# Statistics of x two steps sooner, one W1 load ahead of a store, and the first slot rows loaded at the end of the attention stage

## The diff under test

In the attention stage, VectorE's statistics of row i + 3 of x go from step 9, behind the statistics of x2, to step 7, ahead of row maximum 8 (to step 5 in the iterations before row 0). SyncE issues the load of W1 for expert 4 at the start of iteration 15, not after the store of x2, the load of x and the second half of m; its two splits on ScalarE go one step later. The buffers of the slot rows are held from the start, and their first three loads are issued by SyncE at the end of the attention block, not at the start of the expert block. The steps of the tile numbering change places, with one buffer fewer.

```diff
+ROW_RING = 4
...
+def fetch_rows(sp, io, keep, t):
+
+    row = sp.value_load(keep["tile_row"][0:1, t:t + 1], min_val=0, max_val=EXPERTS * REGION - P)
+    sp.dma_start(keep["rows"][t % ROW_RING][:], io["rows"][bass.ds(row, P), :]
+                 ).then_inc(keep["fetched"][t % ROW_RING], 16)
...
-               (15, 2): (2, 0), (15, 4): (2, 1), (15, 6): (3, 0), (15, 8): (3, 1), (15, 11): (4, 0), (15, 13): (4, 1),
+               (15, 2): (2, 0), (15, 4): (2, 1), (15, 6): (3, 0), (15, 8): (3, 1), (15, 12): (4, 0), (15, 14): (4, 1),
...
-            if i == BATCH:
-                sp.wait_ge(s["scoresT_filled"], HEADS * (BATCH - 1))
-                load_w1(5)
+            if i in (BATCH - 1, BATCH):
+                sp.wait_ge(s["scoresT_filled"], HEADS * (i - 1))
+                load_w1(i - BATCH + 5)
...
-            if i == BATCH - 1:
-                sp.wait_ge(s["scoresT_filled"], HEADS * (BATCH - 2))
-                load_w1(4)
...
         sp.wait_ge(s["x2_stored"], 16 * BATCH)
+        sp.wait_ge(s["tiles_set"], 2)
         sp.wait_ge(s["padded"], 16 * EXPERTS)
         for p in range(2):
             for half in range(2):
                 sp.wait_ge(placed[p][half], PLACE_DMAS * (BATCH // 4))
+        for t in range(ROW_RING - 1):
+            fetch_rows(sp, io, keep, t)
...
+                if step == (7 if i >= 0 else 5) and active(i + LEAD + 1):
+                    ln1_stats(i + LEAD + 1)
                 if step == 8 and active(i - 2):
...
-                if step == 9 and active(i + LEAD + 1):
-                    ln1_stats(i + LEAD + 1)
...
-        for t in range(RING - 1):
-            fetch(t)
         sp.dma_start(wo_raw[:], io["WoT"].rearrange("(c p) n -> p c n", p=P)).then_inc(s["wo_in"], 16)
         sp.dma_start(keep["bo2"][:], io["bo2"].partition_broadcast(P)).then_inc(s["bo_in"], 16)
         for t in TILES:
             if t + RING - 1 < SLOT_TILES:
-                fetch(t + RING - 1)
+                past(sp, s["xT_filled"], t - 1)
+                fetch_rows(sp, io, keep, t + RING - 1)
```

More of the change, by code:

```diff
@@ L781, in _ @@
         tri = sb("tri", [P, E, E])
-        owner, owned = (sb(n, [P, SLOT_TILES, E - 1]) for n in ("owner", "owned"))
+        owner = sb("owner", [P, SLOT_TILES, E - 1])
         tile_of, column = sb("tile_of", [P, SLOT_TILES]), sb("column", [P, SLOT_TILES])
@@ L811, in number_tiles @@
             then(ts(room[:], tiles[:], -1.0, float(REGION // P), ALU.mult, ALU.add))
-            then(tt(owned[:], owner[:], by_tile(room[:, 0:E - 1]), ALU.mult))
-            then(red(column[:], owned[:], AX.X, ALU.add))
+            then(red(tile_of[:], owner[:], AX.X, ALU.add))
+            nc.vector.tensor_copy(keep["tile_expert"][:], tile_of[:]).then_inc(s["tiles_set"], 1)
+            then(tt(owner[:], owner[:], by_tile(room[:, 0:E - 1]), ALU.mult))
+            then(red(column[:], owner[:], AX.X, ALU.add))
             then(tt(column[:], column[:], numbers, ALU.add))
@@ L818, in number_tiles @@
             then(ts(column[:], column[:], float(P), last_row[:], ALU.mult, ALU.min))
-            then(red(tile_of[:], owner[:], AX.X, ALU.add))
             nc.vector.tensor_copy(keep["tile_row"][:], column[:]).then_inc(s["tiles_set"], 1)
-            nc.vector.tensor_copy(keep["tile_expert"][:], tile_of[:]).then_inc(s["tiles_set"], 1)
         def row_max(i, h):
@@ L1023, in sem @@
         return ctx.enter_context(nc.semaphore(name))
-    RING = 4
+    RING = ROW_RING
     ident, w1 = keep["ident"], keep["w1"]
     b1, tile_expert = keep["b1"], keep["tile_expert"]
-    rows = [sb(f"rows{p}", [P, D]) for p in range(RING)]
+    rows, fetched = keep["rows"], keep["fetched"]
     xT_hi = [sb(f"e_xT_hi{p}", [P, KC, P], F32R) for p in range(2)]
@@ L1043, in expert_program @@
         "sig_done up_done g_done wo_in wo_hi_done bo_in combine_step").split()}
-    gathered = [sem(f"e_gathered{p}") for p in range(RING)]
     stored = keep["hidden_stored"]
@@ L1094, in transpose_x @@
         def transpose_x(t):
-            landed(pe, gathered, t)
+            landed(pe, fetched, t)
             past(pe, s["xT_lo_done"], t - 2)
@@ L1355, in build @@
                 "dest": hold("dest", [P, 2, NT]), "before": hold("before", [P, EXPERTS]),
+                "rows": [hold(f"rows{p}", [P, D]) for p in range(ROW_RING)],
+                "fetched": [ctx.enter_context(nc.semaphore(f"fetched{p}")) for p in range(ROW_RING)],
                 "tile_row": hold("tile_row", [P, SLOT_TILES], I32),
```

## The program it belongs to

```python
def reference(x, ctx_1024, ...):            # x, ctx: 16 x 256 x 256, float32
    # attention: 16 heads of 16, keys and values from ctx
    x = x + (softmax(q @ k.T * 0.25) @ v) @ Wo + bo     # q = layernorm(x) @ Wq + bq, per head
    # expert layer: 8 experts, each token goes to its best two
    y = layernorm(x)
    gates = softmax(y @ Wg.T); top two, renormalised -> comb
    for e in range(8):
        a, b = split(y @ W1[e].T + b1[e])
        out = out + ((a * sigmoid(b)) @ Wo.T + bo) * comb[..., e:e+1]
    return x + out
```

## Baseline

| what | before |
| --- | --- |
| time, median of 3 runs | 828.11 us (827.12 to 830.87) |
| the profiled execution: its own time, its span | 834.57 us, 832.8 us |
| PE, DVE, ACT, POOL busy | 82%, 69%, 44%, 31% of the span |
| mean granted clock of TensorE | 0.895 |
| 60 to 400 us (steady attention): PE, DVE, ACT, POOL busy of 340 us | 305.15, 259.73, 203.71, 124.05; clock 0.94; DMA 0.71 |
| 400 to 425 us: PE busy, clock | 19.25 of 25 us, 0.70 |
| 425 to 500 us (end of attention): PE busy, clock | 38.20 of 75 us, 0.55 |
| 500 to 745 us (expert stage): PE busy, clock | 222.56 of 245 us, 0.95 |
| TensorE idle ahead of the q projection's first matmuls (all rows) | 35.1 us, ended by xT_lo of VectorE |

### Profiler output for the unedited kernel

The page is one execution under the profiler, slowest core; times in us unless marked ns, Lnnn a source line. Parts: engine busy times, 40 slices in busy tenths (PEclk is TensorE's granted clock), DMA queues, the critical chain, the costliest instruction groups (busy, mean ns, idle before and its releaser), DMA issues. The chain is left out here.

```text
span 832.8 us, 16430 instructions
## 1 busy us (share of the span) xinstructions
PE 687.0 (82%) x4902; PEld 520.9 (63%) x4902; DVE 577.1 (69%) x1270; ACT 365.4 (44%) x703; POOL 254.7 (31%) x529
## 2 busy tenths in 40 slices
PE   1489998698898888998977315999999999948887
PEld 1476666576676666666545314777777777738776
DVE  4265777588878878778653444777777777737776
ACT  2125656456757656566544202333333333315443
POOL 3120133323445543343352670000000000047773
PEclk9866999899999999999656556999999999968999
DMA  4776766768877776767243643333333333369995
GB/s 121 105 116 98 127 103 156 131 112 140 153 127 129 134 116 136 137 120 141 115 127 123 269 149 90 121 125 123 133 127 128 126 131 130 119 194 278 294 303 180
DMA packets 90500, 120.51 MB, mean 145 GB/s; under 512 B 11264, under 2 KB 73008, under 8 KB 90288
## 3 DMA queue, kind: packets, MB, share of 16 engines
q1 hardware_dynamic: 82224, 94.30, 47.9%
q0 software_dynamic: 8192, 25.17, 10.2%
HBM read 57.51 MB, written 36.44 MB: 113 GB/s over the span
## 5 line engine op out<-in xcount | busy, mean ns | idle before, releaser
L828 DVE TENSOR_REDUCE neg_max<-scores 128x2 f32<-128x512 f32 x256 | 174.6, 688 | 86.8 <-PE scores L489 83.7
L567 ACT ACTIVATE probs<-scoresT 128x512 f32<-128x512 f32 x256 | 151.1, 600 | 140.8 <-PE scoresT L484 140.2
L1258 POOL DMA_INDIRECT pair<-hidden_rows,slot_idx x64 | 65.2, 1019 | 256.7 <-DMA hidden_rows<-g 237.5
L484 PE MATMUL scoresT<-q_stack,k_stack 49*128 49x256 f32 x512 | 122.8, 341 | 11.1 <-DVE neg_max L828 5.6
L489 PE MATMUL scores<-k_stack,q_stack 48*128 48x256 f32 x512 | 122.9, 341 | 1.5 <-DVE neg_max L828 1.3
L484 PEld LDWEIGHTS scoresT<-q_stack,k_stack 49*128 49x128 f32 x512 | 80.1, 203 | 54.5 <-issue 30.4
L1118 ACT ACTIVATE e_xT_hi<-xT_ps 128x256 fp32r<-128x256 f32 x71 | 27.4, 386 | 147.1 <-PE xT_ps L1098 147.1
L985 POOL TENSOR_TENSOR x_res<-x_again,bo_all 128x512 f32<-128x512 f32 x16 | 21.4, 1337 | 217.2 <-DMA x_again<-in_x 217.2
L489 PEld LDWEIGHTS scores<-k_stack,q_stack 48*128 48x128 f32 x512 | 79.6, 202 | 3.8 <-DVE neg_max L828 3.0
L501 PE MATMUL quads_out<-probs,values 128*32 128x256 f32 x1024 | 75.3, 416 | 0.9 <-ACT probs L567 0.9
L1179 DVE TENSOR_TENSOR up<-ha_ps,b_all 128x512 f32<-128x512 f32 x71 | 49.1, 692 | 34.3 <-PE ha_ps L1091 34.3
(11 more groups left out here) (172 smaller groups left out, 1561.4 us busy)
## 6 DMA issues: line engine op xcount, KB each, us to landing
hidden_rows<-g SPq DMA_DIRECT2D x71, 256.0 KB, 2.0
rows<-slot_rows SPq DMA_DIRECT2D x71, 128.0 KB, 2.0
k_stack<-k_hi SPq DMA_DIRECT2D x64, 128.0 KB
q_stack<-q_hi SPq DMA_DIRECT2D x64, 128.0 KB, 4.3
w<-in_W1T SPq DMA_DIRECT2D x8, 1024.0 KB, 5.2
x_rows<-in_x SPq DMA_DIRECT2D x16, 256.0 KB, 5.3
ctxT<-in_ctxT SPq DMA_DIRECT2D x16, 256.0 KB, 5.4
k_stack<-k_lo SPq DMA_DIRECT2D x32, 128.0 KB
```

The lines of the kernel that those rows point to most:

```text
L484: return nc.tensor.matmul(st[:, h % 2, t * TOK:(t + 1) * TOK], stacked(ks, b, h, M_ROW + 1)[:, t * P:(t + 1) * P], stacked(qs, b, h, M_ROW ...
L567: nc.scalar.activation(probs[:, h % 8, :], st[:, h % 2, :], ACT.Exp).then_inc(s["exp_done"], 1)
L828: nc.vector.tensor_reduce(neg_max[:, :, col:col + 1], mx[:, h % 2, :].rearrange("p (t k) -> p t k", t=QT), AX.X, ALU.max, negate=True).the ...
L1258: nc.gpsimd.indirect_dma_start(out=pair[t % RING][k][:], out_offset=None, in_=io["hidden"], in_offset=bass.IndirectOffsetOnAxis(ap=keep["s ...
```

## Expected

TensorE was taken to set the attention stage's pace, waiting each row on VectorE's xT_lo; 10 + 3 - 4 + 2.6 gave about plus 11 us, taken as 8: 836 us, range 818 to 848.

## Timing with the edit

Change in run time: +3.7%.

The changed kernel takes 860.7 us (median of 4 runs) where the kernel before takes 829.49 us beside it: a ratio of 1.0374, with a 95% interval of 1.0332 to 1.0415. That is 31 us slower. The prediction had the way right and the size wrong: 8 us, with a range that ended at 848 us. The profiled execution after took 859.92 us itself.

A forecast was written before the change was run, and what follows sets the result against it.

The forecast's parts named there:

- the load comes too late: Attention stage, step 7: x lands 5.3 us after its issue, at about 296.8, and in-order VectorE stands until then.
- xT_lo comes 1 us later in a row, 10 us in all: Attention stage, step 10: xT_lo starts at about 301.2, not 300.13, in 13 batch rows; counted 0.8 each, plus 10 us.
- TensorE's clock: Attention stage, opposite case: x lands by 294, TensorE's stand gets too short for its clock to fall, 810 us; faster 0.22.
- the row whose load sits behind W1's first loads: Attention stage: the one batch row whose load of x is held up behind W1's first loads costs 3 us more.
- W1 of expert 4: Load issued some 14 us sooner, so ScalarE's stand of 4.35 us before its first split goes: minus 4 us.
- plus 2.6 us for the first slot rows: End of the attention stage: SyncE's three issues, 2.61 us, now lie before the end everything waits for; no gain.

## Review

### Why the prediction had the way right and the size wrong

**The main cause.** The move of the statistics of x from step 9 to step 7 makes the kernel slower, because x has not landed at step 7. VectorE works through its list in order, so it stands in front of row maximum 8 and of the x2 addition until the load is there: 52.7 us from 60 to 400 us, where it stood for 4.5 us before. Eleven rows of the attention stage took 299.5 us and not 267.4 us. The move alone, on the kernel before, took 862.86 us against 829.89 us (ratio 1.0431); the whole change took 860.7 us. With the statistics put back to step 9 and the rest of the change kept, it took 827.13 us. With a second buffer for x, so that its load goes out a batch row sooner, the same move took 817.05 us (ratio 0.9864 to the kernel before), and the kernel with that buffer and the statistics left at step 9 took 827.64 us (0.994). The order itself is then a gain: 10.2 us over eleven rows in the traces, about 6 us of the whole time by the two ratios.

**Held: the load comes too late.** The forecast put x's landing 5.3 us after its issue, from the median of these loads, and had VectorE stand until then. In one row of the changed kernel the statistics started 5.2 us after the issue. The Trainium skill, in "DMA: Bandwidth & Descriptors", section "Anatomy of one DMA", fits about 2.0 us plus the bytes over 436 GB/s for a transfer issued by GpSimd; for the 256 KB of this load that would be an estimate of 2.6 us. This load was issued by SyncE behind six smaller ones, the DMA share was 0.93 in the 6.8 us ahead of it, and 5.2 us was measured; the measurement decides. Whether the other transfers make the difference was not tried. Whoever had gone by the 2.6 us would have had x landed at 294.1 in the kernel before, where it is issued at 291.47 and VectorE is idle until 294.92, and so the change as free or as a gain.

**The mis-sized term: xT_lo comes 1 us later in a row, 10 us in all.** TensorE's q projection waits for xT_lo, and the forecast had it 1.07 us later in each of 13 rows, of which it counted 0.8. Measured from attnT_lo, VectorE's work just ahead of these steps, xT_lo came after 10.26 us in the mean of ten rows and not after 8.19 us (the row held up behind W1's loads left aside): 2.1 us later, 20.6 us in these ten rows alone. So the term was half of what it should have been, or less. The forecast had x landed 4.8 us after attnT_lo and 4.4 us of work behind it; measured were 5.1 and 5.1 us. The longer work has these parts. In four rows W1's low split of 1.22 us stands at step 7. Before, it lay in VectorE's idle time and cost nothing (8.12 to 8.21 us from attnT_lo to xT_lo in these rows, as in five of the six others); behind the stand it is on the path, and these rows took 10.8 us where the six others took 9.9 us. In every second row small steps of the expert choice stand between. And row maximum 10 now needs scores that TensorE makes only after its transposes of xn, and these wait for x2: in four of the ten rows VectorE stood 0.2 to 0.4 us for them. The transposes are where TensorE now stands (32.4 us from 60 to 400 us), and nearly no more ahead of the q projection (22.9 us before, 0.6 us after).

**Left out: TensorE's clock.** The forecast let the clock come into the sum only if the stand got shorter. The part of a row behind xT_lo, with no change in its work, became 8.4 us longer over eleven rows, and the granted clock tells these rows apart: at 1.00 this part lasted 15.2 to 15.4 us, before and after, and below it 16.1 us or more. It was below 1.00 in three of eleven rows before and in ten after. In one row the clock was 0.68 from 300.6 to 306 us, behind a stand of TensorE of 1.44 us, and 0.51 from 290.8 to 294.2 us; over 60 to 400 us it was 0.89, and 0.94 before. The Trainium skill, in "TensorE: Matmul & The Clock Gate", section "What's actually happening", names two levels, 1.2 and 2.4 GHz, and says that recent activity decides between them; the 0.51 and 1.00 of these stretches are these two. How much it adds differs between executions: with the statistics moved alone, the same part of the rows grew by 2.9 us only.

**Held: the row whose load sits behind W1's first loads.** 3 us more were forecast for it; from attnT_lo to xT_lo it grew from 12.69 to 15.72 us.

**W1 of expert 4: right in kind.** Minus 4 us was forecast, as ScalarE's stand for this load goes. The iteration got 5.4 us shorter (31.42 to 25.99 us between two stores of x2), seen with the statistics at step 7 (25.97 us) and at step 9. The times do not confirm it: with the statistics put back, the rest of the change took 827.13 us, a ratio of 0.9977 with an interval of 0.9939 to 1.0014, which ends at a gain of 5 us.

**Wrong: plus 2.6 us for the first slot rows.** The forecast put SyncE's three issues (2.61 us) on the path to the end of the attention stage. They did move there, but SyncE was not the last: from the start of GpSimd's last scatter to e_xT_lo, the operand of the first expert product, it was 10.77 us before and 10.78 us after. The early loads gained nothing either, as the forecast said, since VectorE's preparation ends last: with the loads early, and the statistics put back, TensorE's transposes of the first slot rows were at 492.61 and e_xT_lo at 496.87. What holds the stage's end for those 6.5 us between the last scatter and VectorE's first instruction of the next stage was not tried.

### What to carry to other kernels

Before an instruction that waits for a load is moved forward on an in-order engine, set the load's landing beside the new place: idle time there counts only from the landing on, and what stands behind the instruction pays for the rest. Work that sat in the idle time for nothing, like W1's split here, comes onto the path with it. Where the load can be issued a round sooner, by a second buffer, do that first; here it turned the same move from 862.86 us into 817.05 us, around the 829.89 us of the kernel before.

### What the runs showed of the hardware

TensorE's granted clock fell to 0.51 from 290.8 to 294.2 us of the changed kernel although TensorE was busy for all of the 6.8 us ahead of it, at 1.00. A stand does not always bring a lower clock behind it either: with the statistics moved alone, TensorE stood for 1.53 us ahead of its transposes of xn at 346.30, and the clock was 1.00 in all of that row, while behind the stand of 1.44 us in the changed kernel it was 0.68. What decides it was not settled.

A load of x of 256 KB, issued by SyncE, landed after 5.3 us in the median of the kernel before, and after 10.2 us where two loads of W1, 1 MB each, had gone out just ahead of it (changed kernel, the row with the stand of 9.4 us).
